# A transformer layer with attention: the next batch's preparation spread over pairs 2 to 7, and a new order of the steps

**Profile.** How to read it: one execution, slowest core, us unless ns; L and a number is a source line. 1 busy time by engine, 2 the same in 40 slices (tenths; PEclk the granted TensorE clock), 3 DMA queues, 4 the chain that set the end, 5 groups by cost and what they waited for, 6 DMA issues and landing times.

```text
span 1679.3 us, 27717 instructions
## 1 busy us (share of the span) xinstructions
PE 1480.3 (88%) x9878; PEld 1344.5 (80%) x9878; DVE 1223.3 (73%) x2831; ACT 1209.1 (72%) x2544; POOL 925.9 (55%) x434
## 2 busy tenths in 40 slices
PE   2967999999579999999469999999757999999996
PEld 1855899898459899998458899999646999999986
DVE  2434788888647888888855788888764688888887
ACT  1523888887456888888355788888635688888875
POOL 2011776776335676667525577777424477776650
PEclk9987999999789999999799999999978999999999
DMA  8552121121122322221103232121103221122100
GB/s 188 192 155 67 54 79 54 54 61 48 41 63 60 85 68 65 60 61 54 36 22 87 71 88 79 54 55 54 42 13 76 67 79 54 54 54 54 54 26 26
DMA packets 44066, 111.61 MB, mean 66 GB/s; under 512 B 13152, under 2 KB 19296, under 8 KB 43936
## 3 DMA queue, kind: packets, MB, share of 16 engines
q1 hardware_dynamic: 33344, 100.16, 21.7%
q0 software_dynamic: 1872, 6.04, 1.2%
q10 hardware_dynamic: 8720, 3.70, 1.0%
HBM read 50.10 MB, written 13.63 MB: 38 GB/s over the span
## 4 chain that ended last, share of the span: by engine, by line
PE 69%; ACT 9%; DVE 7%; issue 3%; POOL 3%; DMA 2%; SPq 1%; DVEq 0%; POOLq 0%
PE turn L1290 13%; PE ring L1226 9%; PE ring L1270 8%; PE u_ps L1308 7%; PE u_ps L1309 7%; PE ring L1272 7%; PE ring L1271 7%; PE o_ps L1328 3%; PE o_ps L1329 3%; POOL k_rope L634 2%; PE ring L1194 2%; ACT probs L835 2%; ACT probs_hi L844 2%; PE ring L1251 1%; DMA swapped<-k_rope 1%
## 5 line engine op out<-in xcount | busy, mean ns | idle before, releaser
L1012 DVE TENSOR_TENSOR probs_lo<-turn,probs_hi 128x512 fp32r<-128x512 f32 (+1 forms) x640 | 398.6, 631 | 176.1 <-ACT probs_hi L844 168.9
L1002 DVE TENSOR_SCALAR_CACHE_REDUCE probs<-ring,c_t 128x1024 f32<-128x1024 f32 (+7 forms) x512 | 410.3, 806 | 36.6 <-PE ring L1272 36.3
L835 ACT ACTIVATE probs<-probs,row_min 128x1024 f32<-128x1024 f32 (+7 forms) x512 | 393.6, 771 | 48.9 <-DVE probs L1002 46.4
L844 ACT ACTIVATE probs_hi<-turn 128x512 fp32r<-128x512 f32 (+1 forms) x640 | 336.4, 548 | 93.7 <-PE turn L1290 90.3
L1308 PE MATMUL u_ps<-probs_hi,kv_nat 128*128 128x256 f32 x1152 | 317.5, 300 | 70.2 <-DVE u_pair L1018 49.5
L1290 PE MATMUL turn<-ident,probs 128*128 128x128 f32 x2304 | 353.5, 276 | 13.5 <-DVE probs_lo L1012 9.6
L1290 PEld LDWEIGHTS turn<-ident,probs 128*128 128x128 f32 x2304 | 273.3, 142 | 36.6 <-issue 10.9
L1309 PE MATMUL u_ps<-probs_lo,kv_nat 128*128 128x256 f32 x1152 | 302.3, 286 | 0.0
L1270 PE MATMUL ring<-k_hi,q_hi 128*128 128x512 f32 (+2 forms) x768 | 292.2, 380 | 1.8 <-DVE k_lo L639 1.8
L1308 PEld LDWEIGHTS u_ps<-probs_hi,kv_nat 128*128 128x128 f32 x1152 | 223.3, 194 | 79.0 <-DVE u_pair L1018 51.3
L634 POOL TENSOR_TENSOR k_rope<-k_rope,cos 128x1024 f32<-128x1024 f32 x31 | 74.3, 2398 | 367.6 <-DMA swapped<-k_rope 367.6
(11 more groups left out here) (157 smaller groups left out, 2715.4 us busy)
## 6 DMA issues: line engine op xcount, KB each, us to landing
wp<-wp_scratch SPq DMA_DIRECT2D x32, 640.0 KB, 4.2
wv<-wv_scratch SPq DMA_DIRECT2D x32, 512.0 KB, 3.3
swapped<-k_rope SPq DMA_DIRECT2D x128, 128.0 KB, 2.3
swapped<-q_y SPq DMA_DIRECT2D x64, 128.0 KB, 2.3
swapped<-q_x SPq DMA_DIRECT2D x64, 128.0 KB, 2.3
wp_scratch<-wp_parts SPq DMA_DIRECT2D x8, 640.0 KB, 3.4
x_sb<-in_L_attn_x POOLq DMA_DIRECT2D x4, 1024.0 KB, 6.0
wv_scratch<-wv_parts SPq DMA_DIRECT2D x8, 512.0 KB, 4.3
```

The costliest lines, as they stand in the source:

```text
L835: act.activation(p, p, ACT.Exp, scale=-1.0, bias=row_min[:, r:r + 1], accum_out=row_sum[:, n % 4, w, h:h + 1]).then_inc(exp_ready, 1)
L844: act.activation(probs_hi[:, r % 4, 0:width], turn[r % 2][:, 0:width], ACT.Identity).then_inc(turned_hi, 1)
L1002: dve.tensor_scalar(probs_of(n, w, h), ring[slot_of(item)][:, KEY_COLUMN[qt]:KEY_COLUMN[qt] + keys], c_t[:, qt, ds((at.pair + n // BLOCKS) ...
L1012: dve.tensor_tensor(probs_lo[:, r % 4, 0:width], turn[r % 2][:, 0:width], probs_hi[:, r % 4, 0:width].bitcast(F32), ALU.subtract).then_inc ...
```

**Starting point.**

- median of 3 runs: 1681.71 us (1681.0 to 1683.29)
- the profiled execution: 1681.13 us, span 1679.3 us, mean granted clock of TensorE 0.956
- TensorE busy: 1480.3 us, 88%
- VectorE busy: 1223.3 us, 73%
- ScalarE busy: 1209.1 us, 72%
- GpSimd busy: 925.9 us, 55%

**Reference program.**

```python
B, S, HID = 4, 1024, 256;  NH, HD, RD = 16, 128, 64;  KVC, QC = 64, 192
def layer(x):                                   # x: (4, 1024, 256), float32
    xn = (x - mean(x)) / sqrt(var(x) + 1e-5)    # over the last axis, no gain or bias
    kv_c = xn @ W_kvd + b_kvd                   # (4, 1024, 64)
    q_c  = xn @ W_qd  + b_qd                    # (4, 1024, 192)
    k = concat([heads(kv_c @ W_ku + b_ku, 128), rope(heads(kv_c @ W_kr + b_kr, 64))], -1)
    q = concat([heads(q_c  @ W_qu + b_qu, 128), rope(heads(q_c  @ W_qr + b_qr, 64))], -1)
    v = heads(kv_c @ W_vu + b_vu, 128)
    p = softmax(causal(einsum('bhqd,bhkd->bhqk', q, k) / sqrt(192)))     # 16 heads
    attn = merge_heads(einsum('bhqk,bhkd->bhqd', p, v)) @ W_o + b_o
    ffn  = xn @ binarized(W_ffn).T + b_ffn      # sign times the mean magnitude of the row
    return x + attn + ffn
```

**Patch.**

- The next batch's layer norm leaves pair 6 and VectorE's single stretch. Statistics: four pieces of two tiles on VectorE, in pairs 2 and 3. Their combination and the Newton steps: GpSimd, in pairs 3 and 4. Square root: ScalarE in pair 4. Normalizing (scale and shift): ScalarE, four pieces in pairs 4 and 5.
- The transposes stand in pair 5, the down projections and `linear` in pair 6, `natural` in pair 7. The low parts of the down projections are made by GpSimd, `c_t` has two buffers, and `nat_full` lies in `xn_t`.
- The keys' projection of the next pair is the first thing of a step, the two queries' projections stand apart (end of block 0, start of block 1), and GpSimd's chain lets go of `k_rope` earlier.
- Masks are matmuls inside a group of transposes, ahead of its last one. All four engines' orders within a block are rewritten.
- The output is stored in four parts of two tiles, two of them in pair 7 and two in pair 0 of the next batch. The load of the next x is issued by SyncE.

```diff
-NEXT_PAIR = {(0, 0): [("project", ROPE_K)], (0, 3): [("project", QUERY_X), ("project", QUERY_Y)]}
-Y_BLOCK = 0
-
-END = SCORE_ITEMS
-NEXT_READY = {(1, 3): [("transpose", 0)], (2, 1): [("transpose", 1)], (2, 3): [("down", 0)], (3, 1): [("down", 1)],
-              (5, 3): [("linear", 0)], (6, 3): [("linear", 1)], (7, 3): [("natural", 0)], (7, END): [("natural", 1)]}
-MIDDLE, NEXT_BATCH, FINAL = range(3)
...
+NEXT_PAIR = {(0, 0): (ROPE_K,), (0, 3): (QUERY_X,), (1, 1): (QUERY_Y,)}
+
+NEXT_BATCH = {(5, 3, 0): (("transpose", 0),), (5, 3, 3): (("transpose", 1),), (6, 0, 3): (("down", 0),), (6, 1, 2): (("down", 1),),
+              (6, 2, 2): (("linear", 0),), (6, 3, 2): (("linear", 1),), (7, 3, 0): (("natural", 0),), (7, 3, 2): (("natural", 1),)}
...
+def ring_entries():
+
+    entries = list(PROLOGUE)
+    for g in range(STEPS * BLOCKS):
+        m, n = divmod(g, BLOCKS)
+        b, pair = divmod(m, PAIRS)
+        for x in range(SCORE_ITEMS):
+            if b + 1 < NB:
+                entries += [(what, b + 1, k) for what, k in NEXT_BATCH.get((pair, n, x), ())]
+            if m + 1 < STEPS:
+                entries += [("project", m + 1, k) for k in NEXT_PAIR.get((n, x), ())]
+            entries.append(("score", g, x))
+    return entries
+
+
...
+                if m > 0 and n in (3, 9):
+
+                    engine.wait_ge(k_lo_ready, m * 2 + (1 if n == 3 else 2))
...
-        def low_keys(engine, m, slot):
-            for h, rows in ((1, slice(0, 64)), (0, slice(64, P))):
-                engine.wait_ge(hi_step, m * HI_OPS + 2 - h)
-                engine.tensor_tensor(k_lo[slot][h][rows, :], k_rope[rows, :], k_hi[slot][h][rows, :].bitcast(F32),
-                                     ALU.subtract).then_inc(k_lo_ready, 1)
+        def low_keys(engine, m, h):
+
+            rows = (slice(64, P), slice(0, 64))[h]
+            engine.wait_ge(rope_step, m * ROPE_OPS + (ROPE_OPS if m == 0 else 9 - 6 * h))
+            engine.wait_ge(hi_step, m * HI_OPS + 2 - h)
+            engine.tensor_tensor(k_lo[m % 2][h][rows, :], k_rope[rows, :], k_hi[m % 2][h][rows, :].bitcast(F32),
+                                 ALU.subtract).then_inc(k_lo_ready, 1)
...
-            def store(b):
-
-                sp.wait_ge(acc_ready, (b + 1) * (PAIRS * BLOCKS * 2))
-                sp.dma_start(out[ds(b, 1)].rearrange("a (t p) d -> p (a t) d", p=P), acc[:, :, :]).then_inc(stored, 16)
...
+            def store(b, n):
+
+                sp.wait_ge(acc_ready, (((b + 1) * PAIRS - 1) * BLOCKS + n + 1) * 2)
+                for qt in LONG_SHORT[n]:
+                    sp.dma_start(out[b, qt * P:(qt + 1) * P, :], acc[:, qt, :]).then_inc(stored[n], 16)
+
+            def step(m):
+
+                b, pair = divmod(m, PAIRS)
+                if m + 1 < STEPS:
+                    if pair == PAIRS - 1:
+                        stack(b + 1)
+                    swap(m + 1, 0)
+                    if pair == PAIRS - 1:
+                        spread_keys(0, m * BLOCKS)
+                    if pair == 0 and b > 0:
+                        spread_keys(1, m * BLOCKS)
+                    swap(m + 1, 1)
+                if pair == 0 and b > 0:
+                    store(b - 1, 2)
+                    store(b - 1, 3)
+                if m + 2 < STEPS:
+                    load_wp(m + 2)
+                if m + 1 < STEPS:
+                    load_wv(m + 1)
+                if pair == 1 and b + 1 < NB:
+                    load_x(b + 1)
+                if pair == PAIRS - 1:
+                    store(b, 0)
+                    store(b, 1)
...
+            def combine(b):
+
+                stats, moments, var_eps = T["stats"], T["moments"], T["var_eps"]
+                mean, diff, squares = (moments[:, i, :] for i in range(3))
+                done = (b - 1) * COMBINE_STEPS
+                pool.wait_ge(stats_ready, b * LN_PIECES)
+                pool.tensor_tensor(mean, stats[:, :, 1], stats[:, :, 4], ALU.add)
+                pool.tensor_tensor(diff, stats[:, :, 1], stats[:, :, 4], ALU.subtract)
+                pool.tensor_tensor(squares, stats[:, :, 2], stats[:, :, 5], ALU.add).then_inc(combine_step, 1)
+                pool.wait_ge(combine_step, done + 1)
+                pool.tensor_scalar(mean, mean, -0.5, None, ALU.mult)
+                pool.tensor_scalar(diff, diff, 0.5, None, ALU.mult)
+                pool.tensor_scalar(squares, squares, 1.0 / HID, EPS, ALU.mult, ALU.add).then_inc(combine_step, 1)
+                pool.wait_ge(combine_step, done + 2)
+                pool.tensor_tensor(diff, diff, diff, ALU.mult).then_inc(combine_step, 1)
+                pool.wait_ge(combine_step, done + 3)
+                pool.tensor_tensor(var_eps[:, :], diff, squares, ALU.add).then_inc(combine_step, 1)
+                pool.wait_ge(combine_step, done + 4)
+
+            def refine(b):
+
+                var_eps, rstd, newton = T["var_eps"], T["rstd"], T["newton"]
+                done = (b - 1) * REFINE_STEPS
+                pool.wait_ge(inverse_ready, b)
+                pool.tensor_tensor(newton[:, :], rstd[:, :], rstd[:, :], ALU.mult).then_inc(refine_step, 1)
+                pool.wait_ge(refine_step, done + 1)
+                pool.tensor_tensor(newton[:, :], newton[:, :], var_eps[:, :], ALU.mult).then_inc(refine_step, 1)
+                pool.wait_ge(refine_step, done + 2)
+                pool.tensor_scalar(newton[:, :], newton[:, :], -0.5, 1.5, ALU.mult, ALU.add).then_inc(refine_step, 1)
+                pool.wait_ge(refine_step, done + 3)
+                pool.tensor_tensor(rstd[:, :], rstd[:, :], newton[:, :], ALU.mult).then_inc(refine_step, 1)
+                pool.wait_ge(refine_step, done + 4)
+                pool.tensor_tensor(shift[:, :], T["moments"][:, 0, :], rstd[:, :], ALU.mult).then_inc(refine_step, 1)
+                pool.wait_ge(refine_step, done + 5)
+
+            def down_low(b, k):
+                pool.wait_ge(down_hi, b * 2 + k + 1)
+                pool.tensor_tensor((qa_lo, qb_kv_lo)[k][:, :], (down_a, down_b)[k], (qa_hi, qb_kv_hi)[k][:, :].bitcast(F32),
+                                   ALU.subtract).then_inc(down_lo, 1)
+                pool.wait_ge(down_lo, b * 2 + k + 1)
+
+            def step(m):
+
+                b, pair = divmod(m, PAIRS)
+                more = b + 1 < NB
+                if m + 1 == STEPS:
+                    return
+                rope(pool, m + 1, range(0, 3))
+                low_keys(pool, m + 1, 1)
+                if more and pair in (3, 4):
+                    pool.wait_ge(k_lo_ready, (m + 1) * 2 + 1)
+                    (combine, refine)[pair - 3](b + 1)
+                rope(pool, m + 1, range(3, 8))
+                if more and pair == 6:
+                    pool.wait_ge(rope_step, (m + 1) * ROPE_OPS + 8)
+                    down_low(b + 1, 0)
+                    down_low(b + 1, 1)
+                rope(pool, m + 1, range(8, 9))
+                low_keys(pool, m + 1, 0)
+                rope(pool, m + 1, range(9, 10))
+                if more and pair == 5:
+                    pool.wait_ge(rope_step, (m + 1) * ROPE_OPS + ROPE_OPS)
+                    residual(b + 1)
+                    pool.wait_ge(residual_ready, (b + 2) * NT)
...
+            def next_root(b):
+
+                if b < NB:
+                    act.wait_ge(combine_step, b * COMBINE_STEPS)
+                    act.activation(T["root"][:, :], T["var_eps"][:, :], ACT.Sqrt).then_inc(root_ready, 1)
+
+            def next_apply(b, piece):
+
+                if b < NB:
+                    act.wait_ge(refine_step, b * REFINE_STEPS)
+                    for t in range(piece * LN_TILES, (piece + 1) * LN_TILES):
+                        last = act.activation(xn[:, t, :], x_sb[:, t, :], ACT.Identity, scale=T["rstd"][:, t:t + 1], bias=shift[:, t:t + 1])
+                    last.then_inc(xn_ready, 1)
+
...
+            def next_statistics(b, piece):
+
+                if b < NB:
+                    if piece == 0:
+                        dve.wait_ge(x_loaded, b * 16)
+                    for t in range(piece * LN_TILES, (piece + 1) * LN_TILES):
+                        last = dve.bn_stats(T["stats"][:, t, :], x_sb[:, t, :])
+                    last.then_inc(stats_ready, 1)
+
+            def next_inverse(b):
+                if b < NB:
+                    dve.wait_ge(root_ready, b)
+                    dve.reciprocal(T["rstd"][:, :], T["root"][:, :]).then_inc(inverse_ready, 1)
...
-            def ln_moments_next(at, n):
-                if at.kind == NEXT_BATCH and n < BLOCKS:
-                    layernorm.moments(dve, at.b)
-
-            def ln_normalize_next(at, n):
-                if at.kind == NEXT_BATCH and n < BLOCKS:
-                    layernorm.normalize(dve, at.b)
-
...
+            def sequence(g):
+
+                b, pair, n = g // (PAIRS * BLOCKS), g // BLOCKS % PAIRS, g % BLOCKS
+                if n == 0:
+                    evacuate(g, ROPE_K)
+                    turned_high(g - 1, 0)
```

(210 more changed lines are left out.)

900 lines of the change are left out of this document (408 added, 492 removed).

**Outcome.** New time over old: 0.9011, so faster.

The kernel after takes 1515.99 us (median of 4 runs, 1514.36 to 1516.44); the kernel before took 1681.86 us beside it. The ratio is 0.9011, with a 95% interval of 0.8996 to 0.9027: 165.9 us less. The prediction was 1535 us, with a range of 1490 to 1580.

A forecast was written before the change was run, and what follows sets the result against it. TensorE was taken to bound the kernel inside a batch but not at the change of batch. From 1681.7 us, 120 us of changeover stall gave 1562, and 27 us from steady steps gave 1535 us, range 1490 to 1580.

The forecast's parts named there:

- the changeover's term: In the step preparing the next batch: 40 us of TensorE stall removed, three times, 120 us in all.
- the norm's burst on VectorE: At the change of batch: statistics, Newton steps and eight normalizing operations in one go make TensorE wait, 15.7 us for u_pair.
- VectorE's 17.5 busy us of 20: In TensorE's worst 20 us: VectorE busy 17.5 us, TensorE working 4.3 us at a granted clock of 0.70.
- The steady step: In all 32 steps: reordering was to save 0.85 us a step, 27 us in all.
- the masks' place: In each step: putting 16 masks among transposes may hide 0.05 to 0.1 us each, 0.8 to 1.6 us a step.
- the output's parts: Outside the batches' pace: output in four parts shortens a store, and the tail by a microsecond or two.
- The way to slower: In every step: waiting 5 us for ScalarE or GpSimd's longer chain costs 160 us, giving 1720 us; chance of slower 0.04.

**Why the prediction was right, and where it was not.**

**What bounds the kernel.** The prediction said that TensorE is the pace inside a batch and stands still at the change of batch, so that the change is worth what it takes from there. This was right. TensorE went from 88% to 95% busy with the same 9878 matmuls. In the first batch pair 6 fell from 91.0 to 55.4 us and pair 7 from 54.2 to 44.4 us, while a steady step fell only from 40.39 to 39.88 us.

**The size of the changeover's term.** It was put at 40 us a batch, 120 us in all, read from pair 6 alone, of which 10 us over a steady step were to stay. In the first batch pair 6 fell from 50.6 to 15.5 us over a steady step, 35.1 us; pair 7, which the prediction did not count, fell from 13.8 to 4.5 us, 9.3 us; and pairs 4 and 5, which took over the norm, grew by 4.1 us over two steady steps. That makes 40.2 us net, so the size was met, but by luck: a part that was put too large and two that were put at nothing cancel. Another 4.2 us came from pairs 0 to 3 beyond the shorter steady step.

**The cause of those 40 us.** The prediction laid all of them on the norm's burst on VectorE. That step failed. The main cause of the 166 us is that the steps which prepare the next batch no longer hold TensorE up: the three batches that do so became 148 us shorter, 48.5 us of it in the first. This took three things together. The first is the norm's place: put back alone into the changed kernel, in one go on VectorE in pair 5, the norm took the time from 1516.0 to 1588.3 us, 24 us a batch, and moved alone out of the kernel before it brought 1680.4 to 1632.4 us, 16 us a batch. The second is the chain of down projection, split, stacking transfer and keys' projection: with the down projections, their low parts and `linear` late again the changed kernel took 1560.1 us, 13 to 15 us a batch, and TensorE stood for 9.46 us ahead of pair 7's keys' projection. The third is the new order of the steps. With the norm moved and the transposes, down projections and `linear` early, but the old order, the kernel took 1624.1 us, so that the first two alone brought some 60 of the 166 us and the new order, with its masks and stores, brought the other 105 to 108. In that kernel masks waited up to 3.7 us for ScalarE to empty a tile of the ring of two, and pair 5 took 50.4 us instead of 42.2. That the order pays mainly by emptying the ring in time is argued from these waits; no run took the order apart.

**What the burst was made of.** The prediction took VectorE's 17.5 busy us of 20 for work. About 10 of them were standing. With GpSimd's operations held back until the norm was done, the kernel before took 1652.8 us instead of 1680.4: the eight normalizing operations went from as much as 2.50 us to 0.41 us each, and the longest time that TensorE stood behind the norm, waiting for VectorE's tile `u_pair`, from 15.7 to 5.3 us. The change removes this contention by giving the normalizing to ScalarE, where all eight of the first batch took 0.59 to 0.60 us. The Trainium skill has the mechanism (SBUF — State Buffer, Who interferes with whom): VectorE and GpSimd share a pair of ports to SBUF under an exclusive lock, a `tensor_scalar` in a two-port mode takes it, an operation with two inputs in SBUF meets GpSimd's reads too, and whichever starts first blocks the other for the whole instruction. This case's trace agrees: the long operations last about as long as GpSimd's of 2.3 to 2.4 us, and they vanish when GpSimd is held back. Which port mode VectorE was in, no run here shows.

**The clock.** In the 20 us around the old stall the mean granted clock was 0.70. The keys' projection of pair 7, 50 us later and behind the separate wait of 4.03 us for the stacked parts, took 2.05 us, at 1.2 GHz, against 0.93 us in steady steps at 2.4 GHz; it did so too in the kernel with the norm alone moved, so this half clock belongs to the late chain and not to the burst. After the change the same projection takes 0.94 us, and the granted clock is 1.00 in every stretch of 50 us from 200 to 750 us. A stall so costs more than its length: with the burst put back into the changed kernel the clock was 0.79 and 0.62 in the 40 us around its gap, which is part of why a gap of 16 to 17 us costs 24 us a batch. The Trainium skill says in TensorE: Matmul & The Clock Gate, What's actually happening, that the slow clock is the default and activity releases it; the rows agree.

**The steady step.** The prediction gave it 0.85 us a step, 27 us in all, from the masks' place: 0.05 to 0.1 us for each of 16 masks, a figure for which it had no row. The mechanism was right and the size too large. The step became 0.51 us shorter, 16 us over 32 steps. With the masks alone put behind their groups it was 0.61 us longer, 0.04 us for each mask, and the kernel took 1531.9 us, 15.9 us more than changed.

**Start and end.** The prediction gave the output's parts a microsecond or two. Behind the last accumulation 2.7 us are left instead of 4.9 (1511.7 of a span of 1514.4, and 1674.4 of 1679.3), 2.2 us, as it said. But all that lies outside the three batches, the start and the last batch, became 17.0 us shorter, of which only 4.1 us are eight shorter steady steps. The first keys' projection inside a batch starts at 148.7 instead of 155.7 us, partly because it now stands at the head of its step: in the kernel before, a score of that step begins 2.9 us ahead of it. What else in the new order does it was not separated.

**The sum.** The changeover's 120 us became 136 (147.9 us less 24 shorter steady steps), the steady steps' 27 us became 16, and start and last batch gave another 13 where the sum had none. The last two nearly cancel, and the prediction lies 19 us above the measured 1516 us. That it came so close owes something to luck.

**The way to slower.** It was that ScalarE or GpSimd would become the pace and cost 5 us a step. It did not happen: in steady steps ScalarE is busy for 44.5 of 50 us and TensorE for all of them. Only pairs 4 and 5, where ScalarE has the root and the normalizing, became longer, by 4.1 us over two steady steps in the first batch.

**What stays open.** Undone one at a time in the changed kernel, the burst cost 72 us, the late down projections and `linear` 40 to 44 us and the masks 16 us, some 130 of 166 us. Such effects need not add: starting from the other end, the norm and the early items brought only some 60 us. The new order holds the largest share, and no run took it apart.

**What to carry to other kernels.**

Where one engine sets the pace, look for the steps that are longer than the steady one and list every wait in them, in order of time. The longest wait hides the next: with the burst alone moved the kernel still took 116 us more than with the whole change, for a late transfer and an order of the four engines in which the ring of two tiles was emptied late. And moving rare items early does little by itself if the engines that read them are late: here it brought 8 us in the old order, and undoing it cost over 40 us in the new one. Put a rare piece of work, such as a norm, in pieces small enough to fit the other engines' slack, and check first whether its length is work or standing behind GpSimd. A one-line wait that holds GpSimd back tells the two apart.

**What was not expected of the hardware.**

- A VectorE operation between SBUF tiles took 0.40 us alone and 2.50 us beside GpSimd, six times as long; on a tile of only 128 x 8 it happens as well: a Newton step took 2.28 us (the first row below), and 0.17 us when GpSimd was held back. An added wait on GpSimd made the kernel 28 us faster.
- A mask's record says 219 ns in steady stretches in both kernels (the other two rows), and also with the masks behind their groups, and yet its place between transposes or behind them is worth 0.61 us a step (39.88 against 40.49 us). The duration of a pipelined matmul does not tell what it costs; the distance of steps does.

```profile
L472 DVE TENSOR_TENSOR newton<-newton,var_eps x1: 2275/2275/2275, 425.5 to 425.5; 128x8 f32<-128x8 f32 x1
```

```profile
L1317 PE MATMUL ring<-mask_bf,ident_bf 128*128 128x128 bf16 x22 | 4.5, 219 | 0.0
```

```profile
L1251 PE MATMUL ring<-mask_bf,ident_bf 128*128 128x128 bf16 x20 | 3.9, 219 | 0.0
```
